# Last layer of a graph network: eight tiles of each chunk found by one-hot matmuls instead of four

### What is the reference?

```python
x_j = x[j_idx]; x_i = x[i_idx]          # source row and own row of each edge
msg = jnp.concatenate([x_i, x_j - x_i], axis=-1)
h = jax.nn.relu(msg @ W1 + b1)
h = jax.nn.relu(h @ W2 + b2)
h = jax.nn.relu(h @ W3 + b3)
m = h @ W4 + b4
s = jax.ops.segment_sum(m, i_idx, num_segments=N_NODES)
cnt = jax.ops.segment_sum(jnp.ones((m.shape[0],), m.dtype), i_idx, num_segments=N_NODES)
return s / jnp.maximum(cnt, 1.0)[:, None]
```

### What was edited?

The share of each chunk that is found on chip goes from four tiles to eight, so GpSimd has 29 requests in place of 33 (22 in place of 26 in the last chunk). The index rows and the `hot` tiles are twice as wide, 1024 columns. PE still has one bank for the sum, so it works in two halves of 512 columns: gather and sum of the first half in steps 0 and 1 of a chunk, of the second half in steps 2 and 3, where before half of the blocks were in step 0, the other half in step 1, and the sum in step 2. ScalarE's two moves come for each half. The room comes from two tiles that earlier stages used: `within` is now part of `w_col`, `moved` part of `dst_col`.

```diff
-ONE_SHARE, TWO_SHARES, MLP_SHARE = (SETS[1], CT), (SETS[2], CT), (SETS[1], SETS[1] + BANK // P)
+ONE_SHARE, TWO_SHARES, MLP_SHARE = (SETS[1], CT), (SETS[2], CT), (SETS[1], SETS[1] + 2 * BANK // P)
...
-            within = sb("within", [P, COLS], F32, own)
-            index_rows = [sb(f"index_rows3_{i}", [P, BANK], I16, own) for i in range(2)]
-            hot = [sb(f"hot3_{b}", [P, BANK], BF16, own) for b in range(HI)]
-            moved = [sb(f"moved3_{i}", [SPLIT, BANK], BF16, own) for i in range(2)]
+            within = w_col[:, 0:COLS]
+            index_rows = [sb(f"index_rows3_{i}", [P, 2 * BANK], I16, own) for i in range(2)]
+            hot = [sb(f"hot3_{b}", [P, 2 * BANK], BF16, own) for b in range(HI)]
+            moved = [dst_col[0:SPLIT, :].bitcast(BF16)[:, i * BANK:(i + 1) * BANK] for i in range(2)]
...
-                    def gather_blocks(k, blocks):
-                        if k and not blocks[0]:
-                            pe.wait_ge(row_ready, k)
-                        for b in blocks:
-                            n = k * HI + b
-                            pe.wait_ge(hot_ready, n + 1)
-                            last = nc.tensor.matmul(acc[0:SPLIT, :], parts[:, b, 0:3, :].rearrange("p s c -> p (s c)"), hot[b][:, :],
+                    def gather_half(n):
+                        k, half = divmod(n, 2)
+                        if n:
+                            pe.wait_ge(row_ready, n)
+                        for b in range(HI):
+                            pe.wait_ge(hot_ready, k * HI + b + 1)
+                            last = nc.tensor.matmul(acc[0:SPLIT, :], parts[:, b, 0:3, :].rearrange("p s c -> p (s c)"), hot[b][:, half * BANK:(half + 1) * BANK],
                                                     start=(b == 0), stop=(b == HI - 1))
...
-                        if ahead < CHUNKS and at < 2:
-                            gather_blocks(ahead, range(at * HI // 2, (at + 1) * HI // 2))
-                        if ahead < CHUNKS and at == 2:
-                            sum_up(ahead)
+                        if ahead < CHUNKS and at in (0, 2):
+                            gather_half(2 * ahead + at // 2)
+                        if ahead < CHUNKS and at in (1, 3):
+                            sum_up(2 * ahead + at // 2)
...
-                        if i // NS + 1 < CHUNKS and i % NS == 1:
-                            parts_out(i // NS + 1)
-                        if i // NS + 1 < CHUNKS and i % NS == 2:
-                            rows_out(i // NS + 1)
+                        if i // NS + 1 < CHUNKS and i % NS in (0, 2):
+                            parts_out(2 * (i // NS + 1) + i % NS // 2)
+                        if i // NS + 1 < CHUNKS and i % NS in (1, 3):
+                            rows_out(2 * (i // NS + 1) + i % NS // 2)
...
                         if k:
-                            dve.wait_ge(acc_done, k)
+                            dve.wait_ge(acc_done, 2 * k)
```

More of the change, by code:

```diff
@@ L1905, in _ @@
                             first = k * HOT_TILES + MLP_SHARE[0] - SETS[1]
-                            of = hot_index_dram[1, first:first + BANK // P, :].rearrange("i p -> (i p)")
+                            of = hot_index_dram[1, first:first + 2 * BANK // P, :].rearrange("i p -> (i p)")
                             sp.dma_start(index_rows[k % 2][:, :], of.partition_broadcast(P)).then_inc(hot_index_in[k % 2], 16)
@@ L1933, in turn, with sum_up @@
                         last.then_inc(turns, 1)
-                    def gather_blocks(k, blocks):
-                        if k and not blocks[0]:
-                            pe.wait_ge(row_ready, k)
-                        for b in blocks:
-                            n = k * HI + b
-                            pe.wait_ge(hot_ready, n + 1)
-                            last = nc.tensor.matmul(acc[0:SPLIT, :], parts[:, b, 0:3, :].rearrange("p s c -> p (s c)"), hot[b][:, :],
+                    def gather_half(n):
[5 more added lines that the diff above has]
+                            last = nc.tensor.matmul(acc[0:SPLIT, :], parts[:, b, 0:3, :].rearrange("p s c -> p (s c)"), hot[b][:, half * BANK:(half + 1) * BANK],
                                                     start=(b == 0), stop=(b == HI - 1))
[L1944 to L1948, removed]
+                        last.then_inc(acc_done, 1)
+                    def sum_up(n):
+                        pe.wait_ge(acc_moved, n + 1)
                         for t in range(BANK // P):
-                            last = nc.tensor.matmul(acc[:, t * D:(t + 1) * D], moved[k % 2][:, t * P:(t + 1) * P], sum_parts[:, :], start=True, stop=True)
+                            last = nc.tensor.matmul(acc[:, t * D:(t + 1) * D], moved[n % 2][:, t * P:(t + 1) * P], sum_parts[:, :], start=True, stop=True)
                         last.then_inc(sum_done, 1)
-                    gather_blocks(0, range(HI))
-                    sum_up(0)
+                    for half in range(2):
+                        gather_half(half)
+                        sum_up(half)
                     halves = [slice(a * HID, (a + 1) * HID) for a in range(2)]
@@ L2001, in _, with parts_out, rows_out @@
                 def _(act):
[L2002 to L2010, removed]
+                    def parts_out(n):
+                        act.wait_ge(acc_done, n + 1)
+                        if n >= 2:
+                            act.wait_ge(sum_done, n - 1)
+                        act.activation(moved[n % 2][:, :], acc[0:SPLIT, :], ACT.Copy).then_inc(acc_moved, 1)
+                    def rows_out(n):
+                        k, half = divmod(n, 2)
+                        first = MLP_SHARE[0] + half * BANK // P
+                        act.wait_ge(sum_done, n + 1)
                         if k >= 2:
                             act.wait_ge(used, k - 1)
-                        act.activation(gathered[k % 2][:, MLP_SHARE[0]:MLP_SHARE[1], :].rearrange("p t c -> p (t c)"),
+                        act.activation(gathered[k % 2][:, first:first + BANK // P, :].rearrange("p t c -> p (t c)"),
                                        acc[:, 0:BANK // P * D], ACT.Copy).then_inc(row_ready, 1)
-                    parts_out(0)
-                    rows_out(0)
+                    for half in range(2):
+                        parts_out(half)
+                        rows_out(half)
                     act.wait_ge(weights_in, 16 * LOADS)
@@ L2073, in make_messages @@
                     def make_messages(k):
-                        wait_rows(dve, k, chunk_in, MLP_SHARE, row_ready)
+                        wait_rows(dve, k, chunk_in, MLP_SHARE, row_ready, 2)
                         spread_own_rows(link, k, BY_DST, at_starts)
```

### What does the profiler show before the change?

How to read it: one execution, slowest core, us unless ns; L and a number is a source line. 1 busy time by engine, 2 the same in 40 slices (tenths; PEclk the granted TensorE clock), 3 DMA queues, 4 the chain that set the end, 5 groups by cost and what they waited for, 6 DMA issues and landing times. The chain is left out here.

```text
span 8962.3 us, 141330 instructions
## 1 busy us (share of the span) xinstructions
PE 6166.3 (69%) x41922; PEld 3094.4 (35%) x41922; DVE 6741.0 (75%) x11394; ACT 3946.5 (44%) x5017; POOL 3193.5 (36%) x2943
## 2 busy tenths in 40 slices
PE   2101284339797979797978879796887877656665
PEld 2100242224343434343434334342443434323332
DVE  8877983338797979888888879797997979843443
ACT  0000021006564656565655546564766757523333
POOL 0027667752332324232333233232000000077775
PEclk9999997669998989899989999998999999877777
DMA  2000042227676767676767667674211212111111
GB/s 89 3 14 1 5 132 68 53 54 234 207 251 201 249 207 247 205 246 204 245 205 235 218 212 245 204 251 151 67 55 60 64 52 66 42 19 29 28 25 28
DMA packets 493714, 1158.29 MB, mean 129 GB/s; under 512 B 115153, under 2 KB 150649, under 8 KB 492678
## 3 DMA queue, kind: packets, MB, share of 16 engines
q1 hardware_dynamic: 241952, 815.85, 28.2%
q10 hardware_dynamic: 157440, 298.89, 9.4%
q0 software_dynamic: 93568, 33.84, 2.9%
HBM read 932.28 MB, written 216.20 MB: 128 GB/s over the span
## 5 line engine op out<-in xcount | busy, mean ns | idle before, releaser
L1396 PE MATMUL acc<-dst_hot,parts 128*128 128x512 bf16 x11600 | 2960.0, 382 | 531.1 <-issue 416.6
L1455 ACT ACTIVATE parts_out<-acc 96x1024 bf16<-96x1024 f32 x2320 | 2364.6, 1019 | 1817.0 <-PE acc L1407 1812.0
L1360 POOL DMA_INDIRECT group_best<-best_dram,best_row x1250 | 1381.2, 1105 | 2814.3 <-SPq L1326 2486.9
L1271 DVE TENSOR_SCALAR dst_hot<-dst_rows,node_f 128x2048 bf16<-128x2048 int16 x2910 | 2058.8, 742 | 322.7 <-PE acc L1407 165.0
L1396 PEld LDWEIGHTS acc<-dst_hot,parts 128*128 x11600 | 1048.3, 97 | 1775.2 <-issue 750.2
L905 POOL DMA_INDIRECT gathered<-table_dram,source_index x719 | 822.2, 1143 | 1847.9 <-POOLq L152 1629.0
L300 POOL DMA_INDIRECT got<-edges_dram,record_index x928 | 960.0, 1034 | 837.5 <-DVEq L768 549.3
L1678 PE MATMUL sums_by_dst<-dst_hots,edge_message 128*96 128x512 bf16 x2436 | 880.9, 399 | 282.0 <-DVE dst_hots L1767 278.8
L1407 PE MATMUL acc<-source,parts 128*128 128x128 bf16 x9280 | 909.5, 221 | 3.9 <-DMA source<-source_dram 1.1
L1407 PEld LDWEIGHTS acc<-source,parts 128*128 x9280 | 623.7, 98 | 629.5 <-issue 363.9
L1767 DVE TENSOR_SCALAR dst_hots<-node_row,dst_col 128x640 bf16<-128x640 int16 x2436 | 795.5, 381 | 30.4
(11 more groups left out here) (373 smaller groups left out, 7631.5 us busy)
## 6 DMA issues: line engine op xcount, KB each, us to landing
dst_rows<-step_dst_dram SPq DMA_DIRECT2D x582, 512.0 KB, 4.8
source<-source_dram SPq DMA_DIRECT2D x582, 512.0 KB, 10.5
best_dram<-best_out ACTq DMA_DIRECT2D x580, 256.0 KB
factor<-step_weight_dram ACTq DMA_DIRECT2D x560, 256.0 KB
sources<-source_dram SPq DMA_DIRECT2D x174, 512.0 KB, 3.6
src_rows<-step_src_dram SPq DMA_DIRECT2D x58, 512.0 KB, 5.2
source_dram<-source_made SPq DMA_DIRECT2D x58, 512.0 KB, 2.7
group_best<-best_dram,best_row POOLq DMA_INDIRECT x1250
```

What stands on the lines that cost most here:

```text
L1271: nc.vector.tensor_scalar(hot[k % 2][b][:, :], index_rows[k % 3][:, :], node_f[:, b:b + 1], None, ALU.is_equal).then_inc(hot_ready, 1)
L1360: pool.indirect_dma_start(group_best[:, g, h, :], None, best_dram, bass.IndirectOffsetOnAxis(ap=best_row[:, i:i + 1], axis=0)).then_inc(en ...
L1396: nc.tensor.matmul(acc[n % 3][:, 0:TILE], blocks[b], hot[k % 2][b][:, q * TILE:(q + 1) * TILE], start=(b == 0), stop=(b == DST_BLOCKS - 1))
L1455: act.activation(moved[n % (2 * QUADS)][:, :], acc[n % 3][0:SPLIT, :], ACT.Copy).then_inc(tile_moved, 1)
```

### How long did it take before?

| | before |
|---|---|
| time, median of 3 | 8973.62 us (8961.37 to 8976.18) |
| profiled execution | 8963.98 us, span 8962.3 us |
| mean granted clock of PE | 0.909 |
| busy over the span | PE 69%, DVE 75%, ACT 44%, POOL 36% |
| chain that ended last | POOL 9%, of it L905 9%; issue 3% |
| L905, requests for rows | 719, 822.2 us busy, 1143 ns each |

### Faster or slower?

Change in run time: +0.21%.

| | before | after |
|---|---|---|
| time, median | 8973.21 us | 8990.02 us |
| ratio to before, 95% interval | | 1.0021 (1.0014 to 1.0029) |
| profiled execution's span | 8962.3 us | 8992.9 us |
| L905: requests, busy, mean of one | 719, 822.2 us, 1143 ns | 631, 854.3 us, 1354 ns |
| first to last of these requests (starts) | 7814.07 to 8854.12, 1040.1 us | 7824.75 to 8870.05, 1045.3 us |

The account below looks back on a forecast made before the run. GpSimd bounds the last stage at about 48 us a chunk; the bound passes to a loop of about 44 to 45 us, gaining 22 x 3.7 = 82 us: 8892 us, range 8858 to 8935.

Parts of the forecast that it names:

- the loop through VectorE, PE and ScalarE: Last stage, from one chunk's messages to the next: of 48 us it now left 11.1 idle, so 37 us.
- GpSimd bounded the stage before: Last stage: GpSimd issues requests without a pause, 33 in 48 us, while VectorE waits 11.11 us for gathered rows.
- 1.25 us for an undisturbed request: GpSimd's requests in the last stage: most cost 0.94 + 0.30 = 1.25 us.
- 5.0 us a chunk for four of them: Four plain requests out of each of 22 chunks save 4 x 1.25 = 5.0 us, at most 110 us in all.
- GpSimd's bound falls to about 43 us: Last stage: four requests fewer lower GpSimd's bound by 5.0 us to about 43 us a chunk.
- VectorE's wide f32 work: Stretches GpSimd's requests in the last stage by about 7 us a chunk, which the change leaves as it is.
- the comparisons cost VectorE 3.4 us more a chunk: VectorE's 25 comparisons at doubled width: 0.44 us each at 1024 columns against 0.31 at 512, 3.4 us more a chunk.
- the second gather takes about 5 us at full clock: PE's 25 added matmuls of 512 columns add about 5 us to the loop at full clock.
- the loop becomes 44 to 45 us: Last stage: 37 us plus 3.4, about 5, minus 4.9 plus 4 gives about 44 to 45 us, the new bound.
- its minus 4.9 and plus 4 us: Loop terms for what moves out of step 1 and new waits between PE and ScalarE there and in step 2.
- the 3.7 us a chunk: Gain per chunk once the bound passes from GpSimd to the loop: 22 x 3.7 = 82 us.
- The strongest way to the other side: Second gather at the low clock and longer waits: loop about 50 us, time about 9010 us; slower given 0.03.

### Why was the prediction wrong?

It said 8892 us (8858 to 8935), 82 us faster; measured were 8990.02 us against 8973.21 us, 17 us slower.

The main cause: the change moved both limits of a chunk to about 48 us, where the one limit of before already stood. GpSimd lost four requests a chunk (5.0 us) and got about 5 us a chunk back as longer requests, from the widened comparisons; the loop through VectorE, PE and ScalarE grew from 37 to 48 us. Runs of kernels with one or two parts altered show each. (The changed kernel's ratio to the kernel before is 1.0021; "less than the changed kernel" below is the difference of the ratios.)

- With the comparisons and their index rows widened in the kernel before, and requests and PE's work as they were, it took 9106 us against 8980 us; in the profiled execution its requests were busy 117 us longer.
- With four more requests left out of each full chunk of the changed kernel (their rows are missing from its output), the ratio was 1.0002: about 17 us less, where 105 us of undisturbed requests were gone. So the loop holds the chunk at its length.
- With the rows of the second four tiles written aside and not waited for (they are missing from its output), the ratio was 1.0026: nothing gained, as VectorE then waited 4.9 us a chunk for GpSimd's rows. So GpSimd holds it too.
- With both of these, the ratio was 0.9922, 89 us less.
- With the comparisons 512 columns wide in the changed kernel (the second four tiles get the first four's rows), the ratio was 0.9962, 53 us less. This shortens the loop as well as the requests.
- With the comparisons 512 columns wide and the second rows not waited for, all 29 requests in place, the ratio was 0.9900 (8878.9 us), 109 us less.

Step by step:

- That GpSimd bounded the stage before, with VectorE 11 us idle in a chunk, was right. So were 1.25 us for an undisturbed request and 5.0 us a chunk for four of them.
- That GpSimd's bound falls to about 43 us, as the change leaves the stretch of the requests as it is: this step failed. The stretch was put down to VectorE's wide f32 work, about 7 us a chunk, and the widened comparisons were given no cost to GpSimd. At 512 columns requests under them did take 0.94 us. At 1024 columns the same 25 comparisons made requests 1.28 us long, and in 18 of 22 chunks held one until the last comparison was done (4.45 to 8.41 us). Stretch rose from 143 to 258 us, 115 us, against 110 us saved by 88 requests fewer. With narrow comparisons it was 122 us, and with the other limit gone too the chunk was 43.2 us: the 43 us were right for comparisons that leave GpSimd alone.
- That the comparisons cost VectorE 3.4 us more a chunk: it was 10.0 in place of 7.7 us, 2.3 more. That the second gather takes about 5 us at full clock: it took 5.56 us, with the granted clock at 1.00.
- That the loop becomes 44 to 45 us: this step failed by one edge. The loop was run from the fourth step's last layer straight to the next messages. But the messages also wait for the second half's rows, whose gather is in step 2 and whose sum and move are in step 3, behind all of ScalarE's work of that step: 4.42 us nearly every time. Without that wait, and with requests to spare, the loop measured 44.4 us; with it, 47.8 us and more. The 44.4 us fit the sum, but in part by luck: its term for the comparisons was 1.1 us too high and that for the gather 0.6 us too low, and its minus 4.9 and plus 4 us were not measured one by one.
- So nothing was left of the 3.7 us a chunk that the prediction multiplied by 22 to get its 82 us.
- The strongest way to the other side was named as the second gather at the low clock with longer waits, a loop of about 50 us and 9010 us. The direction came true, but by another mechanism, so that 9010 us lies near the measured time is luck. The second gather ran at 1.00. The clock fell around step 1: it was 0.64 in the stretch of PE's two short waits of 2.06 and 1.79 us and 0.50 on the layers behind them. The sum had 4 us for new waits there; what the low clock cost in them was not measured.

On the stretched requests, the Trainium skill says in "SBUF — State Buffer", section "Who interferes with whom", that a VectorE `tensor_scalar` can enter a two-port mode, and that such an instruction and GpSimd exclude each other, the loser blocked for the whole instruction; and in "DMA: Bandwidth & Descriptors", section "SWDGE vs HWDGE vs iDMA", that GpSimd writes the descriptors of its DMAs into SBUF state behind that lock. That the widened comparisons lengthened the requests by 117 us agrees with that in kind; no run here shows the mode itself. In size the traces differ both ways: 25 comparisons of 512 columns of the same form left requests at 0.94 us, and one request was blocked over some 19 comparisons of 1024 columns (7.61 us, at 0.40 us each), not over one. The measurement decides.

Open is why comparisons of 1024 columns stretch the requests and those of 512 do not, why a request falls into the long block in most chunks but not in all, and whether the gap between two comparisons decides it; widths between 512 and 1024 were not tried.

### What carries over to other kernels?

When an engine's count of requests is cut by giving work to another, ask what the new work does to each request that is left: 12% fewer requests at 18% more each is nothing gained. When a buffer is worked through in two halves, draw the loop through the last half's last consumer, since a wait there, 4.4 us here, is paid in every chunk. And where an edit that should free one limit gains nothing, free both before giving either up: here four requests fewer a chunk gave 17 us, the missing wait for the second rows gave nothing, and the two together 89 us.

### What did the runs show of the hardware?

- Comparisons of int16 into bf16 on VectorE, on 128 partitions, issued back to back: at 512 columns they start every 0.31 us and leave GpSimd's indirect requests at 0.94 us; at 1024 columns they start every 0.40 us and make requests 1.28 us, or hold one for up to 8.41 us until the row of comparisons ends.
- Doubling the columns cost VectorE only 10.0 - 7.7 = 2.3 us over 25 comparisons, 0.09 us each; the indirect cost to GpSimd was about 5 us a chunk, twice as much.
- After a sweep of 25 matmuls that waited for VectorE one by one, PE was busy 1.45 of 3 us (8235 to 8238 us) at a granted clock of 1.00. Over the next 3 us, with two idle spells of 2.06 and 1.79 us that begin or end there, it was busy 0.79 us and the clock was 0.64. From 8241 to 8244 us it was 0.50, the 1.2 GHz level, with PE busy 2.91 us, and from 8247 us on 1.00 again.
